# Turning the values with products against columns of the identity instead of DMA moves and transposes, in a 16-group decoder kernel

### What does this kernel compute?

```python
val = proj[..., :DI]
gate = proj[..., DI:2 * DI]
...
val = sum((conv_w[:, k] * vp[:, k:k + L, :] for k in range(K_))) + conv_b
val = _silu(val).reshape(B, L, H_, HD_)
ld = dt * -jnp.exp(A_log)
...
M = jnp.einsum('blhn,bmhn->bhlm', c_c, b_c) * Lmat      # Lmat = exp of differences of cumsum(ld)
v_h = jnp.transpose(v_c, (0, 2, 1, 3))
Y = M @ v_h
Y = Y + Dv * v_h
...
out = Y * _silu(gate) @ w_out.T
```

### What was edited?

The buffer `v_nat`, its semaphore and `move_v` are gone. `v_transposed` reads `vT` itself: for each of the four sequences of a half it does four f32 matrix products, one for each half jj of the channels and each h2, with the 64 positions of `vT` as the stationary side and 64 columns of the identity as the moving side. These columns are four runs of 16 (`id_heads`). The result for h2 goes to the partitions 64 h2 to 64 h2 + 63 of pA, so pA then holds what it held before, in the same layout. A group has 32 such products in place of 8 transposes. `value_silu`, which overwrites `vT`, now waits for the last `v_transposed` of two groups earlier. All lists of steps are written in a new order (some 1,200 lines); no other step has changed its own instructions, apart from the counts of the `warm` steps: 47 products at the start (before 37) and 119 at the end (before 110).

```diff
-V_MOVES = H
...
-        v_nat = sb("v_nat", [128, GS, 2, L])
...
-            def move_v(n):
-
-                if active(n):
-                    for jj in range(JJ):
-
-                        sp.wait_ge(vT_ready.sem, vT_ready.at(n, jj + 1))
-                        for q in range(4):
-                            for h2 in range(2):
-                                hh = 4 * jj + q
-                                sp.dma_start(v_nat[E * hh:E * hh + E, 0:seqs_in(n), h2, :],
-                                             seqs(vT[n % 2][32 * q + E * h2:32 * q + E * h2 + E, jj, 0:width(n)]))\
-                                  .then_inc(v_nat_ready.sem, 16)
...
             def body(g):
                 load_c(g - 1)
                 load_x(g + 1)
-                move_v(g)
                 move_cum(g, 0)
+                store(g - 4)
                 move_cum(g, 1)
-                store(g - 4)
...
-                act.wait_ge(v_nat_ready.sem, v_nat_ready.at(n - 2, 16 * V_MOVES))
+                act.wait_ge(a_mm.sem, a_mm.at(n - 2, A_VT + 1))
...
+            id_heads = id_f[:, :].rearrange("p (q h e) -> p h q e", q=4, h=2)
+
             def v_transposed(n, half):
                 if half >= halves_of(n):
                     return
-                pe.wait_ge(v_nat_ready.sem, v_nat_ready.at(n, 16 * V_MOVES))
+                pe.wait_ge(vT_ready.sem, vT_ready.at(n, JJ))
                 a_turn(n, A_VT + half)
                 for k in range(half_seqs(n)):
                     s = HALF * half + k
-                    last = pe.transpose(bank(pA, k), flat(v_nat[:, s, :, :]), id_f[:, :])
+                    for jj in range(JJ):
+                        for h2 in range(2):
+                            last = pe.matmul(pA[64 * h2:64 * h2 + 64, 128 * k + 64 * jj:128 * k + 64 * jj + 64],
+                                             vT[n % 2][:, jj, L * s:L * s + L], id_heads[:, h2], start=True, stop=True)
                 last.then_inc(a_mm.sem, per_half(n))
```

More of the change, by code:

```diff
@@ L2543, in fill @@
-                warm(pC, 3)
                 project(0, A_GATE[0], 2)
                 head_pair(0, 0, 4)
+                project(0, A_GATE[1], 3)
                 head_pair(0, 0, 5)
-                project(0, A_GATE[1], 3)
+                cum_transposed(0)
+                warm(pC, 8)
+                weight_products()
                 head_pair(0, 0, 6)
-                cum_transposed(0)
+                v_transposed(0, 0)
                 head_pair(0, 0, 7)
-                weight_products()
@@ L2552, in fill @@
                 head_pair(0, 1, 0)
+                decay(0, 0)
+                v_transposed(0, 1)
+                scores(0, 0)
                 head_pair(0, 1, 1)
-                v_transposed(0, 0)
-                scores(0, 0)
-                v_transposed(0, 1)
-                decay(0, 0)
-                head_pair(0, 1, 2)
                 x_transposed(1)
                 decay(0, 1)
+                head_pair(0, 1, 2)
                 head_pair(0, 1, 3)
+                scores(0, 1)
+                decay(0, 2)
@@ L2562, in fill @@
+                project_dt(1)
                 head_pair(0, 1, 4)
-                decay(0, 2)
-                scores(0, 1)
-                project_dt(1)
+                scores(0, 2)
+                project(1, A_VAL[0], 0)
+                decay(0, 3)
                 head_pair(0, 1, 5)
-                decay(0, 3)
-                project(1, A_VAL[0], 0)
-                scores(0, 2)
                 head_pair(0, 1, 6)
+                scores(0, 3)
+                head_values(0, 0)
+                head_values(0, 1)
@@ L2571, in fill @@
                 decay(0, 4)
                 head_pair(0, 1, 7)
-                scores(0, 3)
+                project(1, A_VAL[1], 1)
                 head_pair(1, 0, 0)
+                scores(0, 4)
                 head_pair(1, 0, 1)
-                project(1, A_VAL[1], 1)
-                keys(0)
-                head_values(0, 0)
-                head_values(0, 1)
+                head_pair(1, 0, 2)
+                cum_sums(1)
+                decay(0, 5)
+                head_pair(1, 0, 3)
@@ L2580, in fill @@
+                project(1, A_GATE[0], 2)
+                head_pair(1, 0, 4)
                 head_values(0, 2)
                 head_values(0, 3)
-                scores(0, 4)
-                cum_sums(1)
-                head_pair(1, 0, 2)
-                head_pair(1, 0, 3)
-                project(1, A_GATE[0], 2)
-                decay(0, 5)
-                head_pair(1, 0, 4)
                 project(1, A_GATE[1], 3)
@@ L2591, in fill @@
                 head_pair(1, 0, 6)
-                head_values(0, 4)
+                keys(0)
                 cum_transposed(1)
@@ L2861, in drain @@
                 weights_transposed(10)
+                head_pair(12, 0, 6)
                 decay(11, 7)
-                head_pair(12, 0, 6)
                 attend(10)
+                scores(11, 6)
                 v_transposed(12, 0)
-                scores(11, 6)
+                scales_spread(9)
                 head_pair(12, 0, 7)
-                scales_spread(9)
-                v_transposed(12, 1)
                 keys(11)
                 scores(11, 7)
-                head_pair(12, 1, 0)
-                decay(12, 0)
+                v_transposed(12, 1)
                 head_values(11, 4)
@@ L2878, in drain @@
                 scores(12, 0)
+                decay(12, 0)
+                head_pair(12, 1, 0)
                 x_transposed(13)
@@ L3005, in drain @@
                 scores(13, 6)
+                keys(13)
                 head_pair(14, 0, 7)
+                scores(13, 7)
+                v_transposed(14, 1)
                 head_values(13, 4)
                 head_values(13, 5)
-                scores(13, 7)
-                v_transposed(14, 1)
-                head_pair(14, 1, 0)
-                head_pair(14, 1, 1)
-                decay(14, 0)
-                keys(13)
                 head_values(13, 6)
@@ L3079, in drain @@
                 scores(14, 7)
+                v_transposed(15, 1)
+                head_values(14, 4)
+                head_values(14, 5)
+                head_values(14, 6)
+                head_values(14, 7)
+                scores(15, 0)
                 decay(15, 0)
+                ffn_down(12)
                 head_pair(15, 1, 0)
@@ L3083, in drain @@
                 decay(15, 1)
-                scores(15, 0)
                 context_values(14)
-                head_values(14, 6)
-                head_values(14, 7)
                 scores(15, 1)
+                output_projection(14)
+                decay(15, 2)
+                scores(15, 2)
+                decay(15, 3)
                 head_pair(15, 1, 2)
-                ffn_down(12)
-                v_transposed(15, 1)
-                decay(15, 2)
+                quantised_transposed(13)
                 head_pair(15, 1, 3)
-                scores(15, 2)
-                output_projection(14)
-                quantised_transposed(13)
-                decay(15, 3)
                 memory_scores(14)
-                decay(15, 4)
                 ffn_up(13, 0)
@@ L3103, in drain @@
                 head_pair(15, 1, 5)
+                decay(15, 4)
                 ffn_up(13, 1)
```

1207 lines of the change are left out of this document (600 added, 607 removed).

### What did one profiled run look like?

How to read it: one execution, slowest core, us unless ns; L and a number is a source line. 1 busy time by engine, 2 the same in 40 slices (tenths; PEclk the granted TensorE clock), 3 DMA queues, 4 the chain that set the end, 5 groups by cost and what they waited for, 6 DMA issues and landing times.

```text
span 876.8 us, 19690 instructions
## 1 busy us (share of the span) xinstructions
PE 818.3 (93%) x7051; PEld 570.0 (65%) x7051; DVE 723.8 (83%) x2189; ACT 738.7 (84%) x1409; POOL 166.3 (19%) x198
## 2 busy tenths in 40 slices
PE   7789999999999999999999999999999999997784
PEld 5565766676676767676776767676767767664442
DVE  3633567989899898989898998989898998889685
ACT  3868779989898999989898989998998989694633
POOL 7101020203112030303031120303130220211110
PEclk9889999999999999999999999999999999999798
DMA  6301121203020211112020302111120302000000
GB/s 184 76 18 25 21 44 31 33 2 63 15 62 16 55 22 48 17 37 39 15 62 15 61 16 53 36 37 16 28 48 16 61 16 49 16 26 13 6 7 24
DMA packets 59261, 31.34 MB, mean 36 GB/s; under 512 B 48122, under 2 KB 50124, under 8 KB 59164
## 3 DMA queue, kind: packets, MB, share of 16 engines
q1 hardware_dynamic: 58732, 28.97, 15.1%
q10 hardware_dynamic: 432, 1.11, 0.5%
HBM read 16.68 MB, written 4.19 MB: 24 GB/s over the span
## 4 chain that ended last, share of the span: by engine, by line
PE 59%; SPq 11%; ACT 11%; DVE 9%; issue 4%; DMA 4%; POOL 0%; ACTq 0%; POOLq 0%; DVEq 0%
PE pM L2325 9%; SPq L524 9%; PE pP L2277 5%; PE pP L2278 4%; PE pP L2279 4%; DMA cum_diag<-cum 3%; PE pDec L2312 3%; PE pY L2341 3%; PE pDec L2313 2%; SPq L512 2%; PE pA L2376 2%; PE pA L2277 2%; PE pC L2408 2%; PE pD L2520 2%; PE pC L2448 2%
## 5 line engine op out<-in xcount | busy, mean ns | idle before, releaser
L2277 PE MATMUL pP<-xn_hi,G_hi 128*128 128x256 f32 x512 | 168.2, 329 | 0.3 <-DVE xn_lo L1605 0.3
L762 ACT ACTIVATE P<-pP 128x512 f32<-128x512 f32 x256 | 150.5, 598 | 17.6 <-PE pP L2279 16.1
L2278 PE MATMUL pP<-xn_lo,G_hi 128*128 128x256 f32 x512 | 144.5, 282 | 0.0
L2279 PE MATMUL pP<-xn_hi,G_lo 128*128 128x256 f32 x512 | 144.4, 282 | 0.0
L2325 PE MATMUL pM<-P,xnT 128*64 128x512 f32 x512 | 138.5, 619 | 0.5 <-DVE ML L1654 0.4
L624 POOL TENSOR_TENSOR rs_c<-ve_c,half_pow 128x4 f32<-128x4 f32 x48 | 48.7, 1014 | 436.6 <-DVE nm_c L1702 288.8
L2277 PEld LDWEIGHTS pP<-xn_hi,G_hi 128*128 128x128 f32 x512 | 97.3, 190 | 38.1 <-issue 14.5
L1654 DVE TENSOR_TENSOR ML<-pM,Lm 128x512 f32<-128x512 f32 x128 | 87.6, 684 | 32.2 <-PE pM L2325 25.4
L2278 PEld LDWEIGHTS pP<-xn_lo,G_hi 128*128 128x128 f32 x512 | 97.4, 190 | 8.4 <-issue 5.0
L771 ACT ACTIVATE Lm<-pDec 128x512 f32<-128x512 f32 x128 | 76.8, 600 | 27.6 <-PE pDec L2313 26.5
L2279 PEld LDWEIGHTS pP<-xn_hi,G_lo 128*128 128x128 f32 x512 | 97.0, 190 | 0.0
(11 more groups left out here) (242 smaller groups left out, 2009.3 us busy)
## 6 DMA issues: line engine op xcount, KB each, us to landing
v_nat<-vT SPq DMA_DIRECT2D x256, 32.0 KB, 2.1
x_in<-in_x SPq DMA_DIRECT2D x16, 256.0 KB, 4.0
x_res<-in_x SPq DMA_DIRECT2D x16, 256.0 KB, 2.7
ctxT<-in_ctx_t SPq DMA_DIRECT2D x16, 256.0 KB
cum_diag<-cum SPq DMA_DIRECT2D x256, 3.0 KB
out_x<-r SPq DMA_DIRECT2D x16, 256.0 KB, 2.1
P<-in_wc ACTq DMA_DIRECT2D x2, 512.0 KB, 7.0
P<-in_wb SPq DMA_DIRECT2D x2, 512.0 KB, 8.6
```

The source lines that it names most:

```text
L762: act.activation(P[:, half, 2 * pair:2 * pair + 2, 0:w], pP[k % 2][:, 0:2 * w].rearrange("p (h l) -> p h l", h=2), ACT.Copy).then_inc(p_co ...
L2277: pe.matmul(dst, w_hi, x_hi, start=True, stop=False)
L2278: pe.matmul(dst, w_hi, x_lo, start=False, stop=False)
L2279: return pe.matmul(dst, w_lo, x_hi, start=False, stop=True)
```

### What were the times without the change?

| what | value |
|---|---|
| median of three runs | 879.39 us (878.04 to 880.06) |
| the profiled execution, its own time | 878.6 us |
| its span, first to last instruction | 876.8 us |
| PE busy | 818.3 us (93%) |
| ACT busy | 738.7 us (84%) |
| DVE busy | 723.8 us (83%) |
| POOL busy | 166.3 us (19%) |
| mean granted clock of TensorE | 0.976 of full speed |
| DMA issues of `v_nat` | 256, 32 KB each, 2.1 us to landing |
| DMA issues of `cum_diag` | 256, 3 KB each |

### What was predicted before the run?

PE was taken as the bound in middle groups, engine chains at the ends; 876.8 + 16.0 - 15.4 + 1.4 - 5 + 0 = 873.8 us of span, plus 1.8 and 0.8: 876.4 us, range 870 to 887.

### Did it help?

Run time went down by 0.78%.

The changed kernel took 872.34 us (median of four runs, 871.59 to 873.9), the kernel before 879.72 beside it: a ratio of 0.9922, with a 95% interval of 0.9903 to 0.9941, so 0.8% faster. The forecast was 876.4 us with a range of 870 to 887. Its direction and range hold; the gain, 7.4 us, was more than twice the 3.0 forecast. The profiled execution spans 869.8 us, 7.0 less than before.

What follows compares the result with a forecast made beforehand.

Steps and rivals of the forecast that it cites:

- The start, -5: Group 0: sums first in SP's queue, first decay product 5.5 us earlier, clock may stay up; -5 us, bounds -2 and -7.5.
- The wait for the sums, -15.4: PE's wait for `cum_diag` before each group's first decay product goes, covered by more PE work; fourteen times 1.1 us.
- The price of the products, +16: PE's turning of the values: 0.94 us a half in place of 0.44, over 32 halves; +16.0 us.
- Handovers, +1.4: Middle groups: small new waits between PE, ACT and DVE, 0.1 us in each of fourteen groups; bounds 0 to 7.
- The end, 0: Last groups: keys' copy earlier, -1.5 us, context values' copy later, +1.5; they cancel, bounds -3 and +3.
- the moves are worth nothing after the start: SP's moves of the values: nobody waits for them after the start, so dropping 256 issues gains nothing by itself.

Runs made afterwards that it cites:

- e4: The changed kernel with group 0's 16 moves put back on SP ahead of the sums, into an unread buffer; 879.22 us, ratio 1.0001.
- e1: The kernel before with the 32 products in place of moves and transposes, all lists in the old order; 881.71 us, ratio 1.0030.
- e8: The changed kernel with moves and transposes in groups 4 to 11, and there the feed-forward's second product one head pair later; 868.49 us, ratio 0.9884.
- e7: The changed kernel with the first turning moved behind the eighth head pair in the middle groups; 879.23 us, ratio 1.0001.
- e6: The changed kernel with 64 adjacent identity columns as moving side in place of four runs of 16; 873.93 us, ratio 0.9943.
- e9: As e8, with the eighth head values and the next group's first scores also one head pair later; 869.89 us, ratio 0.9882.
- e2: The changed kernel with moves and transposes in all groups, the moves ahead of the sums in SP's list; 890.86 us, ratio 1.0137.
- e3: The changed kernel with moves and transposes in groups 4 to 15, products in groups 0 to 3; 878.98 us, ratio 1.0006.

### Why was the prediction right, and where it was off?

**The start, -5.** About right, and the cause is shown. The first decay product came at 41.05, 5.6 us earlier, where 5.5 and "near 41" had been said; e4 shows that this is the place of the sums in SP's queue. The term itself was another sum: these 5.5, less 2.7 for three steps that now stand behind that product, plus a part of what the clock gives back. Measured, it is 5.6 less 2.75 (41.57 to 44.32) plus, as an estimate, 2.9 (half of the 5.79 us that PE worked at 0.50 behind the first decay product of before), so -5.8. Yet group 3 starts 5.4 us earlier, and without the prices and waits of groups 1 to 3 (+2.7 and -3.5) that leaves some -4.5; where the rest went, no run tells.

**The wait for the sums, -15.4.** Right. The spare time was worked out as 13.65 us of work against a way of 11.21; it came out at 13.50, and there is no wait from group 1 on. e1 is the check from the other side: with 0.6 us more work in between, and not 3.5, 0.43 us of the wait are left.

**The price of the products, +16.** The mechanism was right, and its row too (L2469 in the earlier trace rows): a half was worked out as 1.04 less 0.1 at the border, and it is 1.03 with 0.10 saved in the scores ahead of it. The step that was off is the price of what went. I took the four transposes at 0.44 for both halves, from the first turning alone. The second one takes 0.53, from 416.64 in the trace of before until the head values at 417.17:

```profile
416.64 0.60 PE L2400 MATMUL pA<-id_f,v_nat 128*128 128x128 f32 x4
```

So a group pays 2 x 0.93 - 0.97 = 0.89, not 1.00, and e8 gives 0.87 in the new places. Sixteen groups make +14.2.

**Handovers, +1.4.** Nothing: the middle groups have no idle time at all. e7 shows that this was no matter of course; one place later a group costs 0.86 us more.

With both corrected, 14.2 - 15.4 = -1.2 for the groups, where -1.3 was measured and +2.0 forecast. The difference of 3.3, with 0.6 more at the start, is what lies between 876.4 and the result. That the two sums meet so closely is in part luck: the eight middle periods gave -1.9 where these prices and waits make -1.1, and the other seven gave +0.6 where they make -0.9. And -1.2 counts the price of sixteen groups, while -1.3 is measured over fifteen periods. Where the 1.5 us in the outer periods went is open; 1.1 of it lies ahead of group 3. Of the period, 47.27 + 0.89 = 48.16, another 0.1 went at borders of steps that moved; which ones, the runs don't tell.

**The end, 0.** Right in sum, -0.1, which is no sharp test: behind group 15's second decay product the traces of the runs with this end (e4 and e6 to e9 beside the changed kernel) take 118.9 to 121.7 us. The wait of 3.49 us for the keys' copy is gone; the longest one for DVE's rows that PE turns ahead of the feed-forward grew from 3.0 to 5.0.

**What the prediction did not see.** It said that the moves are worth nothing after the start. For the kernel before this holds. In the new lists e2 and e3 show single groups, 1 and 14, in which moves would make PE wait 5.1 to 6.4 us, since 16 issues and a landing, some 13 us, must fit between the values and their turning, and SP must be free. And the price of the products turned out to be partly no price: with transposes the new lists run into DVE's cycle at 47.90, so the products cost 0.16 us a group there and not 0.87. The rule of the Trainium skill ("Perfetto Trace Analysis", section Transposes: a logical transpose should use the transpose) speaks against the change; as to PE's work e8 agrees, 0.87 us a group, and where its moves have time e8 is 0.5 us a group faster. At the start, where they have none, the products win.

### What carries over to other kernels?

Price a replaced step at each of its places: the second turning of a group cost a fifth more than the first, and a step of 64 columns is 0.1 us cheaper behind another of its kind. When an engine's work has just been raised to fill the period, look for the cycle right below it before taking work away again: 0.87 us saved on PE gave 0.16 until DVE's chain was opened. And a queue that feeds two consumers is best freed where both are late, here in group 0 alone: with its 16 moves put back (e4), 6.2 us were lost up to group 1's second decay product, where the whole change gained 7.0.

### What was unexpected of the hardware?

Profiled executions differ in their first 20 us: in the changed kernel's two profiles the projection of group 0 starts at 17.08 and at 18.49 us, and the second decay product at 41.26 and 42.71; all periods behind it agree within 0.05 us. This is 1.4 of the 1.7 us between these two executions; whether the medians of the same kernel, 872.34 and 873.71, differ for the same reason is not shown. It makes periods a better measure than spans. An f32 product whose moving side is four runs of 16 columns takes the same 0.064 us as one with 64 adjacent columns. And a step of the same instructions costs more or less by what stands beside it: the scores 0.91 or 1.01 us, the turning 1.03 or 1.08.
